# The last four steps of a two-layer decoder in an order of their own, and the context copies on ScalarE

## The diff under test

The loop ends after step 15, and what steps 16 to 19 did is written out in a new order for each engine. There the maximum of the scores is taken by thirds, the routing groups are 12-13, 14 and 15, and the 16 weight blocks stand behind the values of tile 15. P_OV_LAST and P_PV2_LAST are other PSUM places for the last tiles. In the loop, ScalarE copies all six context blocks of tiles 1 to 15; tile 0 keeps its two copies on VectorE.

```diff
-        CHOICES = [(0, 4), (4, 4), (8, 4), (12, 3), (15, 1)]
+        CHOICES = [(0, 4), (4, 4), (8, 4), (12, 2), (14, 1), (15, 1)]
-        STEPS = range(0, T + 4)
+        STEPS = range(0, T)
...
-                if s in (T, T + 1):
-                    scatter([9 + 2 * (s - T)])
-                if s == T + 2:
-                    scatter(range(12, 15))
-                if s == T + 3:
...
+            root(5, T15)
+            root(6, T13)
+            pool.wait_ge(CS["x4"], T15 + 1)
+            pool.wait_ge(YS["res"], T14)
+            nc.gpsimd.tensor_tensor(xb2[T15 % 2], X[:, T15, :], rows[:, R_XBV, :], ALU.add).then_inc(YS["xb"], 1)
+            scatter([9, 10, 11])
+            root(6, T14)
+            scatter([12])
+            root(6, T15)
+            scatter([13, 14, 15])
...
-                elif n == 4:
-                    pe.wait_ge(XS["ctD"], 2 * t + 1)
+                elif t == 0 and n == 4:
+                    pe.wait_ge(XS["ctD"], 1)
+                elif t == 0:
+                    pe.wait_ge(XS["ctA"], 1 if n == 3 else 2)
                 else:
-                    pe.wait_ge(XS["ctA"], 4 * t + (1 if n == 3 else 2))
+                    pe.wait_ge(XS["ctA"], blocks_copied(t, n - 2))
...
-                acc = P_PV if G is XS else P_PV2
+                acc = P_PV if G is XS else P_PV2 if t < T15 else P_PV2_LAST
...
+            def key_side(t, turned):
+                nc.tensor.matmul(P_KM, xwl[:], turned[:, XT, :], start=True, stop=True)
+                nc.tensor.matmul(P_KB, turned[:, XT, :], cols[:, XQK:XQK + 1], start=True, stop=True).then_inc(YS["km"], 1)
+            def scores_by_third(t, third):
+                for b in range(2):
+                    m = nc.tensor.matmul(ps[HALF * b:HALF * (b + 1), third, 0:4 * SP], q2T[:, HALF * b:HALF * (b + 1)],
+                                         ctxT[:, (t + 2) % RINGT, b, 4 * SP * third:4 * SP * (third + 1)], start=True, stop=True)
+                m.then_inc(YS["s"] if third == 2 else YS["third"], 1)
+            logit(T12)
+            pe.wait_ge(CS["ao"], T14 + 1)
+            pe.wait_ge(qz, QZ * (T15 + 1))
+            nc.tensor.transpose(P_TR[:, 0:128], sent[1][:, T15, 0:C], ident)
+            pe.wait_ge(CS["x4"], T14 + 1)
+            nc.tensor.transpose(P_TR[:, 128:256], X[:, T14, :], ident).then_inc(TR["pe"], 1)
+            pe.wait_ge(TR["act"], T + 2)
+            pe.wait_ge(RS["lb"], T12 + 1)
+            nc.tensor.matmul(P_FY, tr[0][:, XQT, :], wf[:], start=True, stop=True).then_inc(CS["fy"], 1)
+            key_side(T14, tr[0])
+            values_of(YS, T13, 0)
+            pe.wait_ge(CS["x3"], T15 + 1)
+            pe.wait_ge(YS["qT"], 2 * T14 + 2)
+            nc.tensor.transpose(P_X3T, X3, ident).then_inc(CS["xt"], 1)
+            values_of(YS, T13, 1)
+            pe.wait_ge(CS["xT"], T15 + 1)
+            for n in range(3):
+                m = nc.tensor.matmul(P_H[:, 128 * n:128 * (n + 1)], w1[:, n, :], X3T, start=True, stop=True)
+            m.then_inc(CS["h"], 1)
+            values_of(YS, T13, 2)
+            pe.wait_ge(XS["max"], T)
+            pe.wait_ge(YS["p"], T13 + 1)
+            scores_by_third(T14, 0)
+            pe.wait_ge(CS["hg"], T15 + 1)
+            for n in range(2):
+                nc.tensor.matmul(P_QK[:, 128 * n:128 * (n + 1)], w2[:, n, :], hid[:, n, :], start=True, stop=True)
+            pe.wait_ge(YS["PTa"], 2 * T13 + 1)
+            nc.tensor.matmul(P_V, hid[:, 2, :], w2[:, 2, :], start=True, stop=True).then_inc(CS["w2m"], 1)
+            scores_by_third(T14, 1)
+            pe.wait_ge(CS["q2"], T15 + 1)
+            for b in range(2):
+                m = nc.tensor.matmul(P_S[HALF * b:HALF * (b + 1), :], qk[:, 1, HALF * b:HALF * (b + 1)],
+                                     qk[:, 0, HALF * b:HALF * (b + 1)], start=True, stop=True)
+            m.then_inc(CS["s"], 1)
+            scores_by_third(T14, 2)
+            pe.wait_ge(CS["am"], T15 + 1)
+            pe.wait_ge(CS["v2"], T15 + 1)
+            for b in range(2):
+                h = slice(HALF * b, HALF * (b + 1))
+                m = nc.tensor.matmul(P_AV[h, :], am[h, 0:HALF], v2[h, :], start=True, stop=True)
+            m.then_inc(CS["av"], 1)
+            pe.wait_ge(YS["on"], T13 + 1)
+            nc.tensor.transpose(P_O, on2, ident).then_inc(YS["ot"], 1)
+            pe.wait_ge(YS["oT"], T13 + 1)
+            nc.tensor.matmul(P_OV, oT2, xwv[:], start=True, stop=True).then_inc(YS["vm"], 1)
+            pe.wait_ge(YS["p"], T14 + 1)
+            pe.wait_ge(YS["res"], T13 + 1)
+            probabilities(0, YS, P[1], T14)
+            pe.wait_ge(CS["x4"], T15 + 1)
+            nc.tensor.transpose(P_TR[:, 128:256], X[:, T15, :], ident).then_inc(TR["pe"], 1)
+            probabilities(1, YS, P[1], T14)
+            pe.wait_ge(TR["act"], T + 3)
+            key_side(T15, tr[1])
+            row_turned(T13)
+            probabilities(2, YS, P[1], T14)
+            logit(T13)
+            pe.wait_ge(YS["qT"], 2 * T15 + 2)
+            scores_by_third(T15, 0)
+            scores_by_third(T15, 1)
+            scores_by_third(T15, 2)
+            pe.wait_ge(YS["PTa"], 2 * T14 + 2)
+            for third in range(3):
+                values_of(YS, T14, third)
+            counting(3)
+            pe.wait_ge(YS["on"], T14 + 1)
+            pe.wait_ge(RS["lb"], T13 + 1)
+            nc.tensor.transpose(P_O, on2, ident).then_inc(YS["ot"], 1)
+            pe.wait_ge(YS["p"], T15 + 1)
+            probabilities(0, YS, P[1], T15)
+            pe.wait_ge(YS["oT"], T14 + 1)
+            nc.tensor.matmul(P_OV_LAST, oT2, xwv[:], start=True, stop=True).then_inc(YS["vm"], 1)
+            probabilities(1, YS, P[1], T15)
+            probabilities(2, YS, P[1], T15)
+            values_of(YS, T15, 0)
+            row_turned(T14)
+            values_of(YS, T15, 1)
+            logit(T14)
+            values_of(YS, T15, 2)
+            moe(EX)
+            pe.wait_ge(YS["on"], T15 + 1)
+            pe.wait_ge(RS["lb"], T14 + 1)
+            nc.tensor.transpose(P_O, on2, ident).then_inc(YS["ot"], 1)
+            pe.wait_ge(YS["oT"], T15 + 1)
+            nc.tensor.matmul(P_OV_LAST, oT2, xwv[:], start=True, stop=True).then_inc(YS["vm"], 1)
+            counting(4)
+            for n in range(EX + 1, EX + 3):
+                moe(n)
+            row_turned(T15)
+            for n in range(EX + 3, EX + 5):
+                moe(n)
+            logit(T15)
+            for n in range(EX + 5, EX + 8):
+                moe(n)
+            counting(5)
+            for n in range(EX + 8, 3 * EX):
+                moe(n)
...
             def fused(s):
                 t, c, d, x, e = s, s - 1, s - 2, s - 3, s - 4
                 if t > 0 and live(t):
-                    copy_context(t, 0)
-                    copy_context(t, 2)
-                    copy_context(t, 3)
-                    copy_context(t, 5)
+                    for n in range(6):
+                        copy_context(t, n)
...
+            def second_exponential(t):
+                act.wait_ge(YS["nb"], 3 * t + 3)
+                act.wait_ge(YS["pt"], 3 * t)
+                nc.scalar.activation(P[1][:].rearrange("p (n w) -> p n w", n=3), ps[:, 0:3, 0:4 * SP], ACT.Exp,
+                                     bias=small2[:, v, 1:2], scale=SCALE_X, accum_out=small2[:, v, 2:3]).then_inc(YS["p"], 1)
...
+            copy_probabilities(YS, T14, 0, (XS["pv"], T))
+            act.wait_ge(TR["pe"], T + 3)
+            copy(tr[1].rearrange("p n c -> p (n c)")[:, 128:256], P_TR[:, 128:256], TR["act"])
+            key_side(T15)
+            row_turned(T13)
+            copy_probabilities(YS, T14, 2, None)
+            copy(sent[1][:, T13, 0:C], X[:, T13, :], RS["x2"])
+            second_exponential(T15)
+            outer(T14)
+            copy_probabilities(YS, T15, 0, (XS["pv"], T))
+            copy_probabilities(YS, T15, 2, None)
+            exponential(3)
+            row_turned(T14)
+            copy(sent[1][:, T14, 0:C], X[:, T14, :], RS["x2"])
+            outer(T15)
+            exponential(4)
+            for n in range(EX, EX + 3):
+                copy_moe(n)
+            row_turned(T15)
+            copy(sent[1][:, T15, 0:C], X[:, T15, :], RS["x2"])
+            for n in range(EX + 3, EX + 8):
+                copy_moe(n)
+            exponential(5)
+            for n in range(EX + 8, 3 * EX):
+                copy_moe(n)
...
+            def top(t, third):
+                if third == 2:
+                    dve.wait_ge(YS["s"], t + 1)
+                else:
+                    dve.wait_ge(YS["third"], 2 * (t - T14) + third + 1)
+                nc.vector.tensor_reduce(tops[:, t - T14, third:third + 1], ps[:, third, 0:4 * SP], AX.X, ALU.max).then_inc(YS["top"], 1)
+            def largest(t):
+                v = t % U
+                dve.wait_ge(YS["top"], 3 * (t - T14) + 3)
+                nc.vector.tensor_reduce(small2[:, v, 0:1], tops[:, t - T14, :], AX.X, ALU.max).then_inc(YS["nb"], 1)
...
```

(197 more changed lines are left out.)

22 lines of the change are left out of this document (3 added, 19 removed).

## The computation

```python
x = _layernorm(x + _L0_attn_ref(x, ...))                       # self-attention, 16 heads
x = _layernorm(x + _L0_xattn_ref(x, ctx_1024, ctx_1024, mask)) # q, k, v without projections
x = _layernorm(x + _L0_ffn_ref(x, ...))                        # x rounded to fp8, one product
x = _layernorm(x + _L1_attn_ref(x, ...))                       # gelu MLPs for q, k, v; (q k^T * tril) v; norm
x = _layernorm(x + _L1_xattn_ref(x, ctx_1024, ...))            # softmax(q k^T) v over the context
x = _layernorm(x + _L1_ffn_ref(x, ...))                        # 8 experts, top 2, silu(g) * u
```

## Where the time went without the edit

| | |
|---|---|
| median of three runs | 642.21 us (641.95 to 643.75) |
| profiled execution, its time / its span | 642.77 / 640.8 us |
| mean granted clock of TensorE | 0.951 |
| busy TensorE / VectorE / ScalarE / GpSimd | 562.8 / 402.9 / 352.8 / 186.6 us |
| chain that ended last, by engine | PE 69%, DVE 11%, DMA 6%, issue 6%, ACT 3%, POOL 3% |

### One profiled run, no edit

The page is one execution under the profiler, slowest core; times in us unless marked ns, Lnnn a source line. Parts: engine busy times, 40 slices in busy tenths (PEclk is TensorE's granted clock), DMA queues, the critical chain, the costliest instruction groups (busy, mean ns, idle before and its releaser), DMA issues.

```text
span 640.8 us, 15073 instructions
## 1 busy us (share of the span) xinstructions
PE 562.8 (88%) x5237; PEld 429.6 (67%) x5238; DVE 402.9 (63%) x1249; ACT 352.8 (55%) x709; POOL 186.6 (29%) x354
## 2 busy tenths in 40 slices
PE   4899889878999999999999999998777499999930
PEld 2666556665677667766776776676546399999930
DVE  3899975444676567876667875678535544554535
ACT  2566555457557656665666566556413655656603
POOL 3033221120222122133323232323231424344332
PEclk9899999889999999999999999999867889999985
DMA  4699952122235524642563365230414111111132
GB/s 101 170 291 295 219 146 49 49 49 49 63 84 145 122 68 103 145 105 60 145 153 90 65 153 149 72 89 9 115 43 141 42 35 47 45 49 45 45 124 82
DMA packets 30727, 64.93 MB, mean 101 GB/s; under 512 B 5556, under 2 KB 16572, under 8 KB 30668
## 3 DMA queue, kind: packets, MB, share of 16 engines
q1 hardware_dynamic: 28244, 59.61, 36.5%
q0 software_dynamic: 2144, 4.43, 2.6%
q10 hardware_dynamic: 280, 0.11, 0.1%
HBM read 50.36 MB, written 13.78 MB: 100 GB/s over the span
## 4 chain that ended last, share of the span: by engine, by line
PE 69%; DVE 11%; DMA 6%; issue 6%; ACT 3%; POOL 3%; SPq 1%; POOLq 0%; DVEq 0%; ACTq 0%
PE ps L684 12%; PE ps L547 12%; PE ps L889 10%; PE ps L672 7%; PE ps L541 5%; PE ps L896 5%; DMA t<-in_x 4%; PE ps L780 2%; PE ps L636 2%; PE ps L611 2%; PE ps L583 2%; PE ps L748 1%; POOL rstd L447 1%; PE ps L802 1%; PE ps L810 1%
## 5 line engine op out<-in xcount | busy, mean ns | idle before, releaser
L447 POOL TENSOR_TENSOR rstd<-vare,minus_half 128x1 f32<-128x1 f32 x80 | 44.2, 552 | 228.5 <-DVE vare L1213 227.6
L547 PE MATMUL ps<-ctxT,t 128*64 128x500 f32 x384 | 99.0, 608 | 2.6 <-DVE ctxT L1129 1.5
L684 PE MATMUL ps<-ring,PT 125*64 125x128 f32 x1536 | 94.2, 277 | 0.0
L684 PEld LDWEIGHTS ps<-ring,PT 125*64 125x64 f32 x1536 | 84.5, 138 | 2.8 <-issue 0.8
L889 PE MATMUL ps<-ctxT 128*128 128x128 f32 x560 | 70.7, 281 | 0.0
L889 PEld LDWEIGHTS ps<-ctxT 128*128 128x128 f32 x560 | 67.0, 196 | 0.5
L672 PEld LDWEIGHTS ps<-kc,P 128*125 128x125 f32 x384 | 49.6, 202 | 20.0 <-issue 16.1
L672 PE MATMUL ps<-kc,P 128*125 128x128 f32 x384 | 58.4, 300 | 3.6 <-ACT P L1024 2.3
L920 ACT ACTIVATE PT<-ps 125x512 f32<-125x512 f32 x64 | 37.9, 594 | 41.9 <-PE ps L672 41.9
L1087 ACT ACTIVATE ctxT<-ring 128x512 f32 x70 | 40.1, 621 | 35.0 <-PE ps L889 31.2
L1331 DVE TENSOR_REDUCE small<-ps 128x1 f32<-128x1500 f32 x16 | 27.5, 1720 | 41.7 <-PE ps L547 41.6
(11 more groups left out here) (237 smaller groups left out, 1080.6 us busy)
## 6 DMA issues: line engine op xcount, KB each, us to landing
ring<-in_ctx SPq DMA_DIRECT2D x16, 1344.0 KB
P<-mask_scaled SPq DMA_DIRECT2D x32, 375.0 KB, 5.6
routed<-zeros SPq DMA_DIRECT2D x4, 1950.0 KB, 15.2
ring<-in_ctx SPq DMA_DIRECT2D x16, 156.0 KB
ctxT<-routed SPq DMA_DIRECT2D x35, 65.0 KB, 1.8
wdown<-in_L_ffn_Wdown SPq DMA_DIRECT2D x4, 512.0 KB, 4.3
ring<-expert_out SPq DMA_DIRECT2D x3, 512.0 KB
t<-in_x SPq DMA_DIRECT2D x28, 28.0 KB
```

The lines of the kernel that those rows point to most:

```text
L447: nc.gpsimd.tensor_tensor(rstd[:, v:v + 1], vare[:, v:v + 1], minus_half[:], ALU.pow).then_inc(LN[k]["rs"], 1)
L547: m = nc.tensor.matmul(ps[HALF * b:HALF * (b + 1), third, 0:4 * SP], q[:, HALF * b:HALF * (b + 1)], ctxT[:, (t + 2) % RINGT, b, 4 * SP * t ...
L684: m = nc.tensor.matmul(acc[HALF * b:HALF * (b + 1), :], PT[0:SP, c, HALF * b:HALF * (b + 1)], ctx_in[t % RING][0:SP, SC * b + c, :], start ...
```

## Timing with the edit

Run time went down by 1.6%.

| | before | after |
|---|---|---|
| median (range) | 642.83 us of 4 runs (641.95 to 643.75) | 632.25 us of 4 runs (631.42 to 633.47) |
| profiled execution, time / span | 642.77 / 640.8 us | 632.49 / 630.6 us |
| busy TensorE / VectorE / ScalarE | 562.8 / 402.9 / 352.8 us | 561.5 / 394.5 / 364.0 us |
| mean granted clock | 0.951 | 0.955 |

The ratio is 0.9837, with a 95% interval of 0.9813 to 0.986: 10.6 us less, where 9.0 us less was forecast. (The kernel before had one more run beside the kernel after, which moved its median from 642.21 to 642.83 us.)

What follows compares the result with a forecast made beforehand. TensorE was taken to bound the kernel up to step 15, and a chain of tile 15's small dependent operations to end the stage: 642.2 - 4 - 4 - 2.5 + 1.5 = 633.2 us, range 627.5 to 639.5.

Steps and rivals of the forecast that it cites:

- Two more context copies a step on ScalarE take nothing from TensorE: Loop up to step 15: TensorE bounds it, ScalarE has room, so the copies give nothing, within 1.5 us either way.
- First piece: Tile 15's FFN product to its scores: tile 13's values and tile 14's maximum, in thirds put into gaps, free 4 us.
- Second piece: Tile 15's scores through its routing: with its probabilities close behind its scores, 4 us less.
- Third piece: End of the chain: with tile 14 in its own group two scatters remain of four, 2.5 us less.
- What the forecast gave back: Last steps: an extra one-tile group on VectorE and 16 weight blocks after tile 15's values together cost 1.5 us.
- The way to the other side: ScalarE's six copies delay context transposes 0.4 us in 15 steps, weight blocks eat all but 3 us: 645 us; slower 0.06.

## Afterwards

### Why the prediction was right in its time, and which step was wrong

The main cause of the measured 10.6 us is the new order of the last four steps. From the FFN product of tile 15 to the first expert transpose the kernel takes 51.05 us after for 60.41 us before, 9.36 us less. With only the context copies moved it is 59.88 us, so that this gain needs the order and the groups. 6.89 us of it are idle time of TensorE that went away (18.55 to 11.66 us); 2.47 us are shorter busy time (41.86 to 39.39 us) for no fewer instructions, at clock 0.87 for 0.81, and whether the order brought that clock is not shown. The second cause is the loop, 322.50 for 325.21 us, and moving the copies alone brings it in full (322.47 us), at a ratio of the times of 0.9942 (0.9919 to 0.9966). The time fell into the range, and near its middle, but one step of the reasoning was wrong, and the terms were off in both directions. That the sum came so near is in part luck: in the stretches of the traces the last steps and the loop give 12.07 us, more than the 9.0 us forecast, and a start 2.19 us longer in that execution hid part of it.

- "Two more context copies a step on ScalarE take nothing from TensorE", so the loop gives nothing. This step failed; it gave 2.7 us, beyond the 1.5 us allowed. Before, TensorE's transposes of context block 4 were held until VectorE had copied block 1 behind its own work (17 idle times of matmuls and weight loads, 4.6 us in all); its scores were held 17 times too, by VectorE's copies. Afterwards the transposes wait no more and the scores less (4.1 us for 12.4 us of idle time, weight loads counted in), and a step takes 21.55 us instead of 21.69 us. The forecast had read busy time, 59.94 of 60 us, as proof that TensorE had no room. The 0.06 us of idle time in 60 us would leave no room for 0.14 us a step of 21.69 us. The busy time of matmuls did not show these waits: 4.1 of the 4.6 us stand ahead of weight loads, and the idle time by releaser, weight loads counted in, shows them. The Trainium skill, Perfetto Trace Analysis, in its opening note, calls matmul busy time a bad metric of how close a kernel is to roofline, since matmuls are pipelined. The traces agree in so far as the busy time stood at 59.94 and 60.00 us while the step got shorter. That it is these waits and not VectorE's relief as such was read from the traces; no run moved one copy only.
- First piece, 4 us from FFN product to scores of tile 15 by taking values of tile 13 and the maximum of tile 14 in thirds: the mechanism held and the term was too large. To x4, the row that tile 15's second cross-attention starts from, it gave 3.34 us (18.45 to 15.11 us), and with tile 13's values and tile 14's maximum each in one piece again the way took 18.36 us, up to 1.3 us of it by a lower clock. But probabilities of tile 14 and the turned row and logits of tile 13 were put between x4 and the scores, which took back 1.27 us. The term measured 2.07 us.
- Second piece, 4 us from the scores of tile 15 through its routing: too small, 5.64 us (29.56 to 23.92 us). The parts are 0.57 us in the scores themselves, 1.43 us to the exponential, 1.17 us to the end of the values, 0.70 us to the last norm, 0.94 us to the logits, and 0.83 us to the row numbers. With tile 14's output and choice put ahead of tile 15's again, 1.34 us to the exponential came back, and little else but for the 0.79 us to the logits at a lower clock. Some of the rest is clock: the logits' 0.94 us shrank to some 0.15 us in three kernels with the same order there and clock 0.50 to 0.71 in that stretch. The last norm's 0.70 us goes with the smaller group: with the groups of before put back, the choice for three tiles stood ahead of tile 15's output and the way took 5.04 for 4.18 us.
- Third piece, 2.5 us for two scatters behind the routing in place of four: 1.65 us was measured from row numbers to the first expert transpose. The scatters did leave the chain, but VectorE's block table, ready at 498.67 us, became the last thing waited for. With the groups of before put back the scatters ended it again (8.57 us for 7.82 us), which cost 0.75 us.
- What the forecast gave back, 1.5 us for the extra group and for 16 weight blocks at the end: the blocks gave nothing back. They took TensorE 8.34 us and not 13 us, it finished them at 496.96 us, and then idled 4.74 us until the first block landed. The extra group cost 1.0 to 1.6 us in another place, ahead of tile 15's exponential, inside the second piece: 2.42 us from the end of the scores with it and 1.45 us without, 5.93 and 4.29 us from their start.
- The way to the other side, ScalarE's six copies in a row holding TensorE back by 0.4 us a step: the transposes wait for no copy of ScalarE, since six copies take 2.98 us and the six blocks' transposes 3.14 us in a step (1.11 and 2.03 us). Only the scores wait for ScalarE, and for less than they had waited for VectorE.

The start of the kernel has of the change only the copies of tile 1's context, and yet its profiled length runs from 124.08 to 128.15 us over six kernels, and it is 4.07 us apart in two kernels with the same start. This spread is larger than the 1.44 and 2.11 us, and near the 4.91 us, by which the last steps grew with one part undone. It is why times of 632.98, 633.72 and 635.05 us with one part undone do not rank the parts; the stretches in the traces do, with one execution each and the clock as a reservation. Between the shortest and the longest start TensorE's waits for the loads of x differ by 1.7 us (7.4 and 9.1 us) and its busy time by 3.07 us (104.49 and 107.56 us, at clock 0.99 and 0.96); what sets either is not known.

The new order with the copies left as they were was not run, so the 9.36 us rest on the traces and on the difference between the whole change and the copies moved alone.

### What to carry to other kernels

In a pipeline that drains, as here, the last item's chain of small operations can set the time, and each engine takes what is written first: put earlier items' work into its gaps, and check what an added group or filler stands ahead of. Where an engine is at 99.9% busy, ask its idle time by releaser, weight loads counted in, before saying that nothing is to be had. When parts are worth 1 to 3 us and the start varies by 4 us, compare stretches between marks that both kernels have, and not absolute times, and compare the clock of the stretches too.

### What the runs showed of the hardware

TensorE's clock fell to its lower level (0.50 of full, 1.2 of 2.4 GHz) after stretches in which the engine was idle in parts, and came back after it had worked densely. In the kernel after it was busy for 4.12 of 6 us from 458 to 464 us at clock 1.00, and the next window had 0.56; from 470 to 476 us it was busy for all 6 us at 0.87, and the next had 1.00. But not every stretch with idle parts was followed by a fall: from 482 to 494 us the same kernel was busy for 9.17 of 12 us and kept 1.00. Before, the windows from 464 to 470 and 470 to 476 us had 0.59 and 0.56; after, 0.56 and 0.87, and 1.00 from 484 to 496 us, where three kernels with small changes had 0.72 to 0.86. So in its profile the kernel after has a higher clock in the last steps than before, but kernels near it do not keep that: the way from FFN product to x4 took 15.07, 15.11 and 16.47 us in three kernels with the same order there. The Trainium skill, TensorE: Matmul & The Clock Gate, Part 1: The HAM clock gate, names the two levels, 1.2 and 2.4 GHz. The windows at 0.50 and 1.00 agree with them. The same part of the Trainium skill says of the rise to the upper level in sustained matmul work that its place varies from run to run. With one profile of each kernel, no run here shows this for one and the same kernel, nor separates the place of the switch from the edit.
